# Routed attention with adaptive layer norm: finer side pieces, routed tiles in pairs, exponentials ahead of the side copies

**Profiler page.** The page is one execution under the profiler, slowest core; times in us unless marked ns, Lnnn a source line. Parts: engine busy times, 40 slices in busy tenths (PEclk is TensorE's granted clock), DMA queues, the critical chain, the costliest instruction groups (busy, mean ns, idle before and its releaser), DMA issues.

```text
span 1378.2 us, 21682 instructions
## 1 busy us (share of the span) xinstructions
PE 1246.9 (90%) x7040; PEld 791.6 (57%) x7040; DVE 1131.8 (82%) x1745; ACT 992.6 (72%) x2648; POOL 826.4 (60%) x989
## 2 busy tenths in 40 slices
PE   7479989998999899999999989898999989998986
PEld 5136555755656555665656556575566655565564
DVE  3478889779997899879997799978898789978973
ACT  2178787777787687777877777886778777777871
POOL 0256565574875567566756649657576766666650
PEclk9579999999999999999999999999999999999998
DMA  6444334342543426343353335434254433533210
GB/s 184 110 125 122 105 91 128 98 110 80 142 113 94 111 66 169 83 119 101 85 147 97 95 94 143 107 84 122 69 141 115 98 85 89 149 104 92 64 39 16
DMA packets 100671, 144.26 MB, mean 105 GB/s; under 512 B 13128, under 2 KB 48328, under 8 KB 100560
## 3 DMA queue, kind: packets, MB, share of 16 engines
q1 hardware_dynamic: 100224, 142.34, 39.2%
q10 hardware_dynamic: 336, 0.54, 0.2%
HBM read 49.75 MB, written 9.19 MB: 43 GB/s over the span
## 4 chain that ended last, share of the span: by engine, by line
PE 54%; DVE 28%; ACT 7%; POOL 5%; issue 2%; DMA 2%; SPq 1%; POOLq 0%; ACTq 0%; DVEq 0%
PE aux L1124 40%; PE scores L1124 14%; DVE nmax L1036 12%; ACT probs L776 5%; DVE probs L961 3%; POOL probs L570 3%; POOL q4m L584 2%; DVE stats L875 1%; DVE gT L1056 1%; DMA M<-mask_rows 1%; DVE stage L1076 1%; DVE gT L1061 1%; DVE mv L880 1%; ACT AT L653 1%; DVE eq L945 1%
## 5 line engine op out<-in xcount | busy, mean ns | idle before, releaser
L776 ACT ACTIVATE probs<-scores,nmax 128x512 f32<-128x512 f32 x1024 | 695.5, 692 | 186.0 <-DVE nmax L1036 184.4
L570 POOL TENSOR_SCALAR probs<-probs,coef 128x512 f32<-128x512 f32 x762 | 565.8, 762 | 420.1 <-DVE coef L956 420.1
L1036 DVE TENSOR_REDUCE nmax<-scores 128x2 f32<-128x1024 f32 x512 | 619.9, 1218 | 59.8 <-PE scores L1124 56.5
L1124 PE MATMUL aux<-ident,probs 128*128 128x128 f32 x3072 | 396.6, 280 | 23.3 <-ACT AT L653 23.3
L1124 PE MATMUL scores<-keys,queries 128*128 128x512 f32 x1024 | 390.4, 471 | 17.5 <-ACT probs L776 16.6
L1124 PEld LDWEIGHTS aux<-ident,probs 128*128 128x128 f32 x3072 | 343.6, 143 | 77.4 <-issue 35.9
L1124 PEld LDWEIGHTS scores<-keys,queries 128*128 128x128 f32 x1024 | 171.5, 195 | 151.8 <-issue 80.9
L961 DVE SCALAR_TENSOR_TENSOR probs<-probs,coef 128x512 f32<-128x512 f32 x256 | 235.3, 920 | 0.9 <-ACT probs L681 0.9
L776 ACT ACTIVATION_READ_ACCUMULATOR probs<-scores,nmax 128x1 f32 x1024 | 215.7, 211 | 0.0
L584 POOL TENSOR_TENSOR q4m<-q,M 128x512 f32<-128x512 f32 x128 | 165.2, 1310 | 48.4 <-DMA M<-mask_rows 37.1
L653 ACT ACTIVATE AT<-aux 128x512 f32<-128x512 f32 x256 | 153.8, 601 | 48.6 <-PE aux L1124 44.8
(11 more groups left out here) (140 smaller groups left out, 970.7 us busy)
## 6 DMA issues: line engine op xcount, KB each, us to landing
queries<-stage SPq DMA_DIRECT2D x508, 128.0 KB, 2.7
q<-q_rows SPq DMA_DIRECT2D x64, 256.0 KB
M<-mask_rows SPq DMA_DIRECT2D x128, 128.0 KB
keys<-kT SPq DMA_DIRECT2D x128, 128.0 KB, 2.6
xn<-x SPq DMA_DIRECT2D x8, 512.0 KB, 4.2
q_rows<-qT SPq DMA_DIRECT2D x8, 512.0 KB, 3.5
xs<-x SPq DMA_DIRECT2D x8, 512.0 KB, 9.1
out<-xh SPq DMA_DIRECT2D x7, 512.0 KB, 8.5
```

Source lines behind the costliest of these rows:

```text
L570: last = nc.gpsimd.tensor_scalar(e, e, coef[:, h % 2, t, s:s + 1], 1.0, ALU.mult, ALU.mult)
L776: e = nc.scalar.activation(probs[:, w % 2, t, s, :], tile[:, n, :], ACT.Exp, bias=nmax[:, w % 2, t, s:s + 1], accum_out=den[:, w % 2, t, s ...
L1036: nc.vector.tensor_reduce(nmax[:, w % 2, t, s0:s0 + 2], tile[:], X, ALU.max, negate=True).then_inc(nmax_ready, 1)
L1124: return nc.tensor.matmul(out_, lhs, rhs, start=start, stop=stop, **kw)
```

**Timings so far.**

| | before |
|---|---|
| median of 3 runs | 1381.46 us |
| lowest and highest | 1379.86 and 1389.88 us |
| profiled execution | 1379.99 us |
| its span | 1378.2 us, 21682 instructions |
| mean granted TensorE clock | 0.961 |
| PE busy | 1246.9 us, 90% |
| PE weight loads (PEld) | 791.6 us, 57% |
| DVE busy | 1131.8 us, 82% |
| ACT busy | 992.6 us, 72% |
| POOL busy | 826.4 us, 60% |
| chain that ended last | PE 54%, DVE 28%, ACT 7%, POOL 5% |

**Reference program.**

```python
# x: 8 batches x 512 rows x 256;  H, D, R, S, top-k = 8, 32, 6, 2, 2;  DV = 64
mod = (silu(c) @ wmod).reshape(8, 6, 1, -1)
sa, ca, ga, sb, cb, gb = (mod[:, n] for n in range(6))
ga = (2 * (ga >= 0) - 1) * maximum(abs(ga), 0.25)      # gb likewise
h = layernorm(x) * (1 + ca) + sa

q, k, v = h @ Wq, h @ Wk, h @ Wv                         # split into 8 heads
scores = softmax(einsum('hbtd,dn->hbtn', q, Wgate))      # 4 routed experts
w, idx = top_k(scores, 2);  w = w / sum(w)
full = one_hot(idx + 2, 6) weighted by w;  full[..., :2] = 1 / 2
rw = full / sum(full);  mask = (rw != 0)                 # 6 experts, 2 always on
qe, ke, ve = (q @ Wq_exp) * mask, (k @ Wk_exp) * mask, v * mask
attn = softmax(einsum('rbqhd,rbkhd->rbhqk', qe, ke) / sqrt(32))
o = sum over r of (attn @ ve) * rw
o = o * silu(h @ Wg)
x = x + ga * (o @ Wo)

h = layernorm(x) * (1 + cb) + sb
hq = where(h > 0.33, 0.5, where(h < -0.33, -0.5, 0))
x = x + gb * (hq @ (ternary(weight) + rram_variation).T)
```

**Modification.** Steps 2 and 3 of a head, and 6 and 7, become a pair: the order of the tiles is (0,0), (1,0), (0,1), (1,1), (2,0), (3,0), (2,1), (3,1), each as (block of rows, routed or not). PE computes both routed tiles at the first step of the pair, and then the rule products of both, four matmuls in four groups of rows; it reports both tiles as full together. The rules are loaded twice, once for each tile of a pair, one head ahead together with the keys. The side products of steps 2 and 6 are copied out at steps 3 and 7. ACT takes a step's exponentials first and its side products after them. On DVE the two statistics, their follow-up and the ternary step are split over several steps. The table `BESIDE` is laid out anew: `PV` in two halves, `ao` in four pieces, `v` in four equal column blocks, and `k` 1 in the first head of the batch that uses it.

```diff
-FIRST_STATISTICS, FIRST_NORM, SECOND_STATISTICS = (0, 4), (1, 6), (3, 5)
-LOGIT_EXP, ROUTING, ROUTING_STEPS, TERNARY, COUNTS = (4, 3), (4, 4), 12, (6, 1), (7, 6)
+FIRST_STATISTICS, FIRST_MOMENTS, FIRST_NORM = ((0, 0), (0, 2)), (0, 4), (1, 0)
+SECOND_STATISTICS, SECOND_MOMENTS = ((3, 4), (3, 6)), (4, 0)
+LOGIT_EXP, ROUTING, ROUTING_STEPS, TERNARY, COUNTS = (4, 4), (4, 4), 12, ((6, 0), (6, 2)), (7, 7)
 PREPARES = ((2,), (3,), (4,), (5,), (6,), (7,), (H,), (H + 1,))
 DEPTH = 4
 TURN, SIDES, FOLD, FOLD_TAKEN, GATES = (3, 2), (3, 2), (4, 4), (4, 4), (4, 5)
 ADDS = {3: 0, 5: 1, 6: 2, 7: 3}
 SUMS = SLOTS - 1
+TILE_AT = ((0, 0), (1, 0), (0, 1), (1, 1), (2, 0), (3, 0), (2, 1), (3, 1))
 TILES = H * STEPS
 RING = 3
-V1 = (H - 2) * DV
 KINDS = {
     "pre": (False, False, True), "first": (True, False, True), "mid": (True, True, True),
     "last": (True, True, False), "tail": (False, True, False),
...
 BESIDE = {
...
-    (2, 0): [("AT", 0, 1, 0)], (2, 1): [("AT", 0, 2, 0)], (2, 2): [("qx", 4, 0)], (2, 3): [("AT", 0, 3, 0)],
-    (2, 4): [("ao", 1, -1)], (2, 5): [("vl", 0)], (2, 6): [("g", 0, 0)], (2, 7): [("AT", 1, 0, 0)],
-    (3, 0): [("AT", 1, 1, 0), ("hT", 0, 1)], (3, 1): [("AT", 1, 2, 0), ("hT", 1, 1)], (3, 2): [("qx", 5, 0)],
-    (3, 3): [("AT", 1, 3, 0)], (3, 4): [("q", 0, 1)], (3, 5): [("PV", 0, 0)], (3, 7): [("AT", 2, 0, 0)],
...
+    (2, 0): [("AT", 0, 1, 0)], (2, 1): [("AT", 0, 2, 0)], (2, 2): [("q", 0, 1)], (2, 3): [("AT", 0, 3, 0), ("qx", 4, 0)],
+    (2, 4): [("ao", 1, -1)], (2, 5): [("ao", 2, -1)], (2, 6): [("AT", 1, 0, 0)], (2, 7): [("ao", 3, -1)],
+    (3, 0): [("AT", 1, 1, 0)], (3, 1): [("AT", 1, 2, 0)], (3, 2): [("g", 0, 0)], (3, 3): [("AT", 1, 3, 0), ("qx", 5, 0)],
+    (3, 4): [("PV", 0, 0, 0)], (3, 5): [("PV", 0, 1, 0)], (3, 6): [("AT", 2, 0, 0)], (3, 7): [("q", 1, 1)],
...
 }
+LATER = {2: 3, 6: 7}
...
+def taken_at(kind, w, j):
+
+    if j in LATER:
+        return []
+    return [x for k in range(STEPS) if LATER.get(k, k) == j for x in beside(kind, w, k)]
 
...
-        rules = sb("rules", [P, DEPTH // 2, 2, T], BF16)
+        rules = sb("rules", [P, 2, 2, T], BF16)
...
             def load_rules(b, h):
 
-                for n in range(S):
-                    sp.dma_start(rules[rule_rows(h % 2, n), h % DEPTH // 2, :, :],
-                                 mask_rows[bass.ds(b, 1), 3 * NE * h:3 * NE * (h + 1)].rearrange(
-                                     "b (k e) t -> (b e) k t", e=NE)[:, n::2 - n, :]).then_inc(rules_loaded[h % DEPTH], 16)
+                for u in range(2):
+                    for n in range(S):
+                        sp.dma_start(rules[rule_rows(u, n), h % 2, :, :],
+                                     mask_rows[bass.ds(b, 1), 3 * NE * h:3 * NE * (h + 1)].rearrange(
+                                         "b (k e) t -> (b e) k t", e=NE)[:, n::2 - n, :]).then_inc(rules_loaded[h % 2], 16)
 
             def load_q4(b, h):
 
...
-                        if rel == 1:
-                            sp.wait_ge(k_low, (i + 1) * KC + KC)
+                        sp.wait_ge(k_low, (i + rel) * KC + (h // HG + 1))
                         load_keys(h)
+                        load_rules(i + rel, h)
...
+                def side(w, j):
+
+                    for item in taken_at(kind, w, j):
+                        name, n, b = item[0], item[1], i + item[-1]
+                        if name in ("hT", "h2T"):
+
+                            m = n + (2 * KC if name == "h2T" else 0)
+                            take(item, (hT[:, b % 2] if name == "hT" else h2T)[:, n, :], ACT.Identity, scale=modT[:, m + KC, bass.ds(b, 1)],
+                                 bias=modT[:, m, bass.ds(b, 1)])
+                        elif name == "q":
+                            if scores_:
+                                act.wait_ge(q_stored, (i + 1) * 16)
+                            take(item, qT[:, n, :])
...
+                        if not scores_:
+                            side(w, j)
...
-                            t, routed = j // 2, j % 2
+                            t, routed = TILE_AT[j]
                             m = i * TILES + w * STEPS + j
                             tile = scores[m % RING]
                             act.wait_ge(nmax_ready, m + 1)
...
                             if j == STEPS - 1:
                                 nc.scalar.activation(ez[:, w % 2], nmax[:, w % 2], ACT.Exp).then_inc(ez_ready, 1)
+                            side(w, j)
...
-                def statistics(k, rows, part=slice(0, QT)):
+                def statistics(k, rows, part):
 
                     for t in range(part.start, part.stop):
-                        n = mark(nc.vector.bn_stats(stats[:, t, :], rows[:, t, :]))
-                    need(n)
+                        stats_at[k] = mark(nc.vector.bn_stats(stats[:, t, :], rows[:, t, :]))
+
+                def moments(k, part=slice(0, QT)):
+
+                    need(stats_at[k])
                     mean, odd, var = (mv[:, k, a, part] for a in range(3))
...
-                def ternary():
-
-                    taken(dve, i, kind, ("h2T", KC - 1, -1))
-                    above = xh[:].rearrange("p t c -> p (t c)")
-                    h2 = h2T[:].rearrange("p k n -> p (k n)")
-                    link(nc.vector.tensor_scalar(above, h2, TH_X, None, ALU.is_gt))
-                    nc.vector.scalar_tensor_tensor(h2, h2, -TH_X, above, ALU.is_lt, ALU.subtract).then_inc(xq_ready, 1)
+                def ternary(k):
+
+                    taken(dve, i, kind, ("h2T", k, -1))
+                    above = xh[:, half_of(k), :].rearrange("p t c -> p (t c)")
+                    link(nc.vector.tensor_scalar(above, h2T[:, k, :], TH_X, None, ALU.is_gt))
+                    nc.vector.scalar_tensor_tensor(h2T[:, k, :], h2T[:, k, :], -TH_X, above, ALU.is_lt, ALU.subtract
+                                                   ).then_inc(xq_ready, 1)
...
-                        for item in beside(kind, w, j):
+                        for item in taken_at(kind, w, j):
                             name, n = item[0], item[1]
                             if name == "PV":
                                 aux_is_full(dve, i, kind, item)
-                                nc.vector.scalar_tensor_tensor(gT[:, n, :], bank(kind, item)[:], 0.5, gT[:, n, :],
-                                                               ALU.mult, ALU.mult).then_inc(dve_took, 1)
+                                cols = slice(HID * item[2], HID * (item[2] + 1))
+                                nc.vector.scalar_tensor_tensor(gT[:, n, cols], bank(kind, item)[:, 0:HID], 0.5,
+                                                               gT[:, n, cols], ALU.mult, ALU.mult).then_inc(dve_took, 1)
...
-                            if (w, j) == SECOND_STATISTICS:
+                            if (w, j) in SECOND_STATISTICS:
                                 dve.wait_ge(summed, i)
-                                statistics(1, xs)
-                            if (w, j) == TERNARY:
-                                ternary()
+                                statistics(1, xs, half_of(SECOND_STATISTICS.index((w, j))))
+                            if (w, j) == SECOND_MOMENTS:
+                                moments(1)
+                            if (w, j) in TERNARY:
+                                ternary(TERNARY.index((w, j)))
                         if after:
-                            if (w, j) == FIRST_STATISTICS:
+                            if (w, j) in FIRST_STATISTICS:
                                 dve.wait_ge(x_for_norm, i * 16 + 32)
-                                statistics(0, xn)
+                                statistics(0, xn, half_of(FIRST_STATISTICS.index((w, j))))
+                            if (w, j) == FIRST_MOMENTS:
+                                moments(0)
...
                     elif name == "v":
-                        for kc in range(KC):
-                            last = mm(ps[:, 0:V1], hT[:, b % 2, kc, P * n:P * (n + 1)], Wv[:, kc, 0:V1], kc == 0, kc == KC - 1)
-                    elif name == "vl":
                         for t in range(QT):
                             for kc in range(KC):
-                                last = mm(ps[:, P * t:P * (t + 1)], hT[:, b % 2, kc, P * t:P * (t + 1)], Wv[:, kc, V1:H * DV],
-                                          kc == 0, kc == KC - 1)
+                                last = mm(ps[:, P * t:P * (t + 1)], hT[:, b % 2, kc, P * t:P * (t + 1)],
+                                          Wv[:, kc, P * n:P * (n + 1)], kc == 0, kc == KC - 1)
...
-                        taken(pe, i, kind, ("AT", 2 * n + 1, QT - 1, item[-1]))
+                        first = item[2] * (QT // 2)
+                        taken(pe, i, kind, ("AT", 2 * n + 1, first + QT // 2 - 1, item[-1]))
+                        cols = slice(P * first, P * (first + QT // 2))
                         for k in range(QT):
                             for a in range(2):
```

(172 more changed lines are left out.)

1 line of the change is left out of this document (removed), and 24 rows, old and new, of the table BESIDE.

**After the run.** Run time went up by 20.1%.

The changed kernel takes 1660.43 us (median of 4 runs, 1656.87 to 1662.02), and the kernel before, beside it, 1380.66 us: a ratio of 1.2013, 95% interval 1.1948 to 1.2078. It is 20% slower.

The account below looks back on a forecast made before the run. PE was taken to bound the kernel (93% busy), with DVE close behind. From 1381 us, 50 for rule products and 15 for statistics came off and 40 for late copies came on: 1356 us, range 1318 to 1402 us.

Parts of the forecast that it names:

- The rule products: PE, routed tiles: four row groups at once for two tiles halve the steps, 128 times 0.39 us, 50 us less.
- The finer statistics: DVE statistics in two pieces: ACT idles less before exponentials, 54 us at most over eight batches, counted as 15 us.
- The late copies: Side-bank copies after the exponentials: PE at times finds a bank untaken, 0.3 us on each of 128 groups, 40 us.
- the way to the other side: Paired step's side product copied only after both tiles' exponentials: PE stands 0.9 us per group, 115 us, about 1431 us.
- The loop from pair to pair: Four-tile loop of maximum, exponentials, copies and matmuls: 9.3 us against 9.8 us now, leaving a gain of some 64 us.
- the ring of three score tiles: Score buffers: a pair's second routed tile needs the buffer of the tile three before; no separate size given.

**Why the prediction was wrong.**

The forecast was 1356 us, faster; the kernel took 1660 us.

**The main cause** is that the side products (transposed attention `AT`, its product with the values `PV`, projections and the like) are copied out of their two PSUM banks too late, because ScalarE (ACT) takes a step's exponentials first, and at paired steps both tiles' exponentials. Two single edits of the changed kernel show it. With ACT's old order put back alone, the kernel took 1436 us: 224 us less than 1660, of a loss of 280. With only the side products of steps 2 and 6 copied out at their own steps again, pairs and exponentials first kept, it took 1486 us: 175 us less. (The two overlap, so they don't add up.) And the new order alone, in the kernel before, took it from 1382 to 1598 us. TensorE (PE) waited for ACT's `AT` copies 48 us before, 161 us in the changed kernel, 34 us with the old order and 82 us with the copies at their own steps. PE works in order with two side banks, so a product that finds its bank untaken also holds up the score tile behind it, then its maximum, then ACT's exponentials: ACT's wait for maxima went from 184 to 484 us.

**The rule products, 50 us less PE work: right in size, and nearly all of it was lost again.** PE was busy on them 100.5 us before and 51.1 us after. With exponentials first and every copy at its own step, the kernel took 1486 us with pairs and 1501 us without: 15 us of the 50, while PE's wait for a free score tile rose from 45 to 80 us. The Trainium skill, TensorEngine Tiling (Array Packing), section "PSUM Bottleneck", says that tiling speeds up TensorE but not the evacuation of PSUM. The trace agrees: a copy of `AT` took 601 ns on average before and after. The far longer waits for these copies came from their place in ACT's order and not from the packed matmuls: with pairs and ACT's old order PE waited 34 us for copies of `AT`, less than the 48 us before.

**The finer statistics, 15 us: the mechanism was right, the size partly by luck.** With pairing and order both undone, which leaves the pieces, the table and the order of tiles, the kernel took 1369 us, 13 us less than before (8 to 18), and ACT's wait for maxima fell from 184 to 134 us. The statistics account for that fall: behind their blocks ACT had idled 60 us in all before, and idled 7 us with the pieces. (The forecast took both blocks of a batch at the 3.35 us of the first; the second cost 5.95 us.)

```profile
777.11 0.69 ACT L776 ACTIVATE probs<-scores,nmax 128x512 f32<-128x512 f32 x1 [5.95 <-DVE nmax L1036]
```

ACT's idle time was worth far less than itself, as forecast: PE, the bound, idled 27 us less. But the 13 us are a net, since PE was also busy for 17 us more, with 768 more matmuls at about the same clock (0.965 against 0.961), and the sum had no term for that. No run has the statistics in pieces alone.

**The late copies, 0.3 us for each of 128 groups of four tiles, 40 us: this step failed.** It was a guess with no row under it. The order alone cost 224 us with pairs, or 1.75 us a group, and 132 us without. I had named the right mechanism as the way to the other side, at 0.9 us a group and 1431 us; that lay outside my own range and was still 229 us short. Neither price was worked out, and neither had a term for the delay going round: late product, late tile, late maximum, late exponentials, late next copy.

**The loop from pair to pair, 9.3 against 9.8 us: it didn't bound as I had it.** I took it as a limit that left 64 us to gain. It had left out the side banks, through which the loop also passes. And it had a term too large: two exponentials with their sums were put at 1.8 us, the lengths added up, but ACT starts to read a sum before its exponential's recorded end, and the two take 1.45 us, so that the loop was nearer to 8.3 us (an estimate, three tiles at 0.35 us less).

```profile
909.05 0.69 ACT L792 ACTIVATE probs<-scores,nmax 128x512 f32<-128x512 f32 x1 [1.56 <-DVE nmax L1058]
...
909.64 0.19 ACT L792 ACTIVATION_READ_ACCUMULATOR probs<-scores,nmax 128x1 f32 x1
909.73 0.68 ACT L792 ACTIVATE probs<-scores,nmax 128x512 f32<-128x512 f32 x1
910.30 0.20 ACT L792 ACTIVATION_READ_ACCUMULATOR probs<-scores,nmax 128x1 f32 x1
```

With ACT's old order, pairs and their late copies together cost 1436 - 1369 = 67 us despite 50 us less work. With exponentials first and the copies at their own steps, pairs don't cost on balance (1486 against 1501 us). Whether the 67 us are the late copies or the ring of three score tiles isn't shown: pairs with the old order and copies at their own steps weren't run. The traces point to the late copies. Of the 95 us that PE idled more, its waits before side products, behind ACT or DVE, make up 83 us (17.2 to 99.8), and its waits before score tiles behind ACT 11 us (53.5 to 64.1).

**DVE standing before a `qx` subtraction** (it takes a query product of a later head less ACT's rounded copy of it, so it waits for that late copy) was the rival inside the cause, with 171 us of waits. Moving the subtraction behind the next maximum took the wait away and changed the time from 1660 to 1647 us; DVE then waited for scores instead (188 to 329 us). So it was mostly a symptom, worth 13 us of the 280.

**The clock** took part, and no term of my sum had it. Of the 224 us between the changed kernel and the same kernel with ACT's old order, 163 are PE's idle time; the other 62 are PE busy for longer on the same instructions, 1297.1 us at a mean granted clock of 0.911 against 1235.4 us at 0.958. With two levels, full and half, these means put 295 and 120 us at the lower one, and work at half speed in the difference would lose up to 87 us: by this estimate the clock can carry the 62. It goes the same way in the kernel before with the new order alone, busy 1334.0 us at 0.916 against 1246.9 us at 0.961, where the estimate gives up to 80 of the 87 us. No run held the clock, so this share is argued and not shown.

**What to carry to other kernels.**

The engine that empties the banks which the bounding engine fills should do that first, even when its own main work looks more urgent: with two banks and engines that work in order, a late copy comes back as a late input for that same main work. Price a reordering by following one buffer around the whole loop until it is filled again, and ask what stands behind it in each queue. A long wait on a side engine should be tested by moving it, since it may only be the place where another wait shows. And when several changes come in one, time them apart: here the finer pieces, the table and the order of the tiles gained 13 us together, under 280 us of loss.

**What the runs showed of the hardware that was not expected.**

A gap of PE can be followed by slower work. In the changed kernel PE idled 2.13 us before 922.85. The granted clock was at its upper level of 2.4 GHz through the gap and just after it, and then fell to its lower level of 1.2 GHz while PE was already busy again, so that the mean is 0.60 and 0.67 in the next two windows. The windows (PE, PEld, DVE, ACT, POOL busy; clock; DMA):

```profile
918.00:920.70 2.70, 2.70 (x16) 1.71 (x14) 2.70 (x3) 2.06 (x6) 2.70 (x3) 1.00 0.25 80
920.70:922.80 2.10, 0.02 (x1) 0.00 (x0) 1.97 (x2) 1.86 (x6) 2.10 (x3) 1.00 0.24 81
922.80:925.00 2.20, 2.15 (x10) 0.66 (x10) 0.00 (x0) 0.45 (x1) 2.20 (x4) 0.60 0.00 0
925.00:927.50 2.50, 2.50 (x16) 1.28 (x16) 1.82 (x2) 0.61 (x2) 2.50 (x5) 0.67 0.16 25
927.50:930.00 2.50, 2.50 (x22) 1.32 (x20) 1.94 (x4) 0.98 (x4) 2.50 (x3) 1.00 0.62 147
```

Sixteen matmuls of `PV` took 2.49 us there, partly at the lower level, and 1.95 us right after:

```profile
925.52 2.49 PE L1151 MATMUL aux<-AT,v 128*64 128x256 f32 x16
...
928.60 1.95 PE L1151 MATMUL aux<-AT,v 128*64 128x256 f32 x16
```

Another gap of nearly the same length was followed by nothing of the kind: PE was idle for 2.21 us before 937.85, and the clock stayed at 1.00.

```profile
935.00:937.80 2.80, 0.64 (x3) 0.19 (x1) 2.77 (x7) 2.04 (x7) 0.00 (x0) 1.00 0.43 116
937.80:940.00 2.20, 2.15 (x17) 2.02 (x18) 0.56 (x5) 2.20 (x6) 0.00 (x0) 1.00 0.26 101
```

The Trainium skill, TensorE: Matmul & The Clock Gate, "Part 1: The HAM clock gate", has these two levels and says that the throttle follows how busy the PE has been. Over whole runs the traces agree: the mean clock was 0.958 to 0.965 where PE idled up to 199 us, 0.945 to 0.947 at 196 to 236 us, and 0.911 to 0.923 at 258 us or more. In that order the runs don't line up exactly, so idle time in all isn't what alone sets it, and why the one gap was followed by a fall and the other not stays open.
